# Local attention and a mixture of experts on one core: attention ordered by half batches, expert weight halves kept in DRAM

### Which function is being tuned?

```python
# x: (4, 1024, 128); 16 heads of 8; each token attends to itself and its two neighbours (cyclic)
def attn(x):
    xp = x @ Wp.T + bp
    q, k, v = (xp @ Wq.T + bq) * scale, xp @ Wk.T + bk, xp @ Wv.T + bv      # split into heads
    kn, vn = k[:, idx], v[:, idx]                                            # idx: (s-1, s, s+1)
    p = softmax(einsum('bshd,bsnhd->bshn', q, kn))
    return einsum('bshn,bsnhd->bshd', p, vn).reshape(b, s, d) @ Wo.T + bo

def ffn(x):                                                # 8 experts, the best 2 per token, hidden size 512
    comb = weights_of_top_2(softmax(x @ router_w.T + router_b))              # normalised to 1
    shared = gelu(x @ shared_w1.T + shared_b1) @ shared_w2.T + shared_b2     # all 4096 tokens
    return shared + sum(comb[:, e] * expert_e(x) for e in range(8))

x = x + attn(layernorm(x))
x = x + ffn(layernorm(x))
```

### Which lines change?

The steps of attention are placed one by one in four flat lists, one for each engine, at the grain of half a batch (512 tokens) or of one or two groups of 128 tokens, so that steps of two batches alternate. The high and low parts of the expert weights are written to DRAM (`wx`) and each expert tile loads its weights from there; six raw buffers and three buffers of parts take the place of two raw buffers and `w_all`. Stages get buffers of their own that had shared memory with the transposed activations or with attention. The expert tiles' first-layer weights are fetched two tiles ahead and their rows three, where it was one and two. The reciprocal root of the second layernorm moves from VectorE to GpSimd for three of the four batches. All six shared tiles ahead of the experts now stand behind the projections of the last batch, as the first six in the order of tokens; two of six stood within the last batch's steps.

```diff
+    wx = nc.dram_tensor("expert_weights", (EXPERTS, 2, P, 2 * FF), fp32, kind="Internal").ap()
...
-        w_all = sb("w_all", [P, EXPERTS, 4, FF], fp32r)
...
-        stage = [xt[:, SEQ:SEQ + 4 * FF].rearrange("p (w f) -> p w f", w=4) for xt in (xt_hi, xt_lo)]
-        xs_hi = [xt[:, SEQ + 4 * FF:SEQ + 4 * FF + SLOT] for xt in (xt_hi, xt_lo)]
-        xs_lo = [xt[:, SEQ + 4 * FF + SLOT:SEQ + 4 * FF + 2 * SLOT] for xt in (xt_hi, xt_lo)]
...
+        STAGE = 4 * FF
+        work = sb("work", [P, 2 * STAGE + 4 * SLOT], fp32r)
+        stage = [work[:, k * STAGE:(k + 1) * STAGE].rearrange("p (w f) -> p w f", w=4) for k in range(2)]
+        xs_hi = [work[:, 2 * STAGE + k * SLOT:2 * STAGE + (k + 1) * SLOT] for k in range(2)]
+        xs_lo = [work[:, 2 * STAGE + (2 + k) * SLOT:2 * STAGE + (3 + k) * SLOT] for k in range(2)]
+        RAWS, PARTS = 6, 3
+        w_parts = [work[:, k * 2 * FF:(k + 1) * 2 * FF].rearrange("p (w f) -> p w f", w=2) for k in range(PARTS)]
+        h_sb = sb("h_sb", [P, FC, SLOT])[:, :, :]
+        yt = [sb(f"yt{i}", [P, SLOT])[:, :] for i in range(2)]
+        raw = [h_sb[:, c, :] for c in range(FC)] + yt
+        y_sb = [sb(f"y_sb{i}", [P, SJ, D])[:, :, :] for i in range(2)]
+        xs = [sb(f"xs{i}", [P, SJ, ROW])[:, :, :] for i in range(2)]
...
+        HALF = NEIGH * 512
+        ARENA = 2 * SEQ + 2 * HALF + SEQ + 3 * (SEQ + 2) + NEIGH * SEQ
...
+        weighted = [piece(HALF).rearrange("p (n t) -> p n t", n=NEIGH) for _ in range(2)]
...
+            def load_piece(n):
+                wait(sp, raw_lo, n - RAWS + 1)
+                src = raw_piece(n)[0]
+                to = raw[n % RAWS]
+                if n % 2:
+                    sp.dma_start(to.rearrange("p (c d) -> p c d", c=FC),
+                                 src.rearrange("(c p) d -> p c d", p=P)).then_inc(raw_in[n % RAWS], 16)
+                else:
+                    sp.dma_start(to, src).then_inc(raw_in[n % RAWS], 16)
+            def keep_parts(n):
+                m = n - 2
+                sp.wait_ge(raw_lo, n + 1)
+                sp.dma_start(wx[m // 2, m % 2], w_parts[m % PARTS].rearrange("p w f -> p (w f)").bitcast(fp32))\
+                    .then_inc(w_out[m % PARTS], 16)
             for n in range(WEIGHT_PIECES):
+                load_piece(n)
+                if n - RAWS + 1 >= 2:
+                    keep_parts(n - RAWS + 1)
+            for n in range(WEIGHT_PIECES - RAWS + 1, WEIGHT_PIECES):
+                keep_parts(n)
             sp.wait_ge(ends_known, 1)
...
+            def load_weights(sp, k, par, layer):
+                e = sp.value_load(slot_w[0:1, bass.ds(k, 1)], min_val=0, max_val=EXPERTS - 1)
+                wait(sp, (ex.up, ex.down)[layer], FC * (k - 1))
+                sp.dma_start(stage[par][:, 2 * layer:2 * layer + 2, :].bitcast(fp32),
+                             wx[bass.ds(e, 1), layer].rearrange("a p (w f) -> p (a w) f", w=2))\
+                    .then_inc(ex.w_in[layer][par], 16)
...
+            def load_tile(sp, i, par, half):
+                if runs(i, -2, SLOT_TILES):
+                    load_weights(sp, i + 2, par, 0)
+                if runs(i, -3, SLOT_TILES):
+                    load_rows(sp, i + 3, 1 - par)
                 if runs(i, -1, SLOT_TILES):
+                    load_weights(sp, i + 1, 1 - par, 1)
+            load_weights(sp, 0, 0, 0)
+            load_weights(sp, 0, 0, 1)
+            load_weights(sp, 1, 1, 0)
+            sp.wait_ge(pad_out, 16 * (EXPERTS + 1))
+            for c in range(BATCHES):
+                sp.wait_ge(scattered[c], 16 * 2 * TB)
+            load_rows(sp, 0, 0)
+            load_rows(sp, 1, 1)
+            load_rows(sp, 2, 0)
+            pipeline(sp, SLOT_TILES, 3, 0, load_tile, done=3)
...
+            def scale2(c):
+                pool.wait_ge(stat2, c + 1)
+                link(g.tensor_scalar_add(rstd2[:, :], mv2[:, :, 1], EPS))
+                g.tensor_tensor(rstd2[:, :], rstd2[:, :], half_neg[:, 0:TB], ALU.pow).then_inc(pow2, 1)
...
+            scale1(1)
+            add_bo(0)
+            low_parts(2)
+            scale1(2)
+            low_parts(2)
+            scale1(3)
+            add_bo(1)
+            low_parts(6)
+            add_bo(2)
+            low_parts(5)
+            number_rows(0)
+            scale2(0)
+            add_bo(3)
+            low_parts(3)
+            rows_ready(0)
+            scatter(0, range(0, 3))
+            number_rows(1)
+            scale2(1)
+            scatter(0, range(3, TB))
+            rows_ready(1)
+            scatter(1, range(TB))
+            scale2(2)
+            number_rows(2)
+            rows_ready(2)
+            scatter(2, range(TB))
+            number_rows(3)
+            link(g.memset(pad_rows[:, :, :], 0.0))
+            link(g.memset(pad_rows[:, :, D:D + 1], float(PAD_TOKEN)))
+            g.memset(pad_rows[:, :, D + 1:D + 2], -1.0).then_inc(pad_ready, 1)
+            rows_ready(3)
+            scatter(3, range(TB))
...
+            def high_parts(many):
+                for _ in range(many):
+                    n = next(pieces)
+                    m = n - 2
+                    _, hi, _ = raw_piece(n)
+                    act.wait_ge(raw_in[n % RAWS], 16 * (n // RAWS + 1))
+                    if m >= PARTS:
+                        act.wait_ge(w_out[m % PARTS], 16 * (m // PARTS))
+                    a.activation(hi, raw[n % RAWS], ACT.Copy).then_inc(raw_hi, 1)
...
+            evacuate(0, range(8))
+            norm1_half(1, 0)
+            norm1_half(1, 1)
+            high_parts(3)
+            exp_scores(0)
+            evacuate(1, range(0, 2))
+            high_parts(1)
+            evacuate(1, range(2, 4))
+            probs_high(0)
+            evacuate(1, range(4, 6))
+            high_parts(1)
+            evacuate(1, range(6, 8))
+            norm1_half(2, 0)
+            norm1_half(2, 1)
+            high_parts(10)
+            exp_scores(1)
+            evacuate(2, range(0, 2))
+            probs_high(1)
+            norm1_half(3, 0)
+            evacuate(2, range(2, 4))
+            norm1_half(3, 1)
+            evacuate(2, range(4, 6))
+            transposed2(0, (0,))
+            evacuate(2, range(6, 7))
+            transposed2(0, (1,))
+            evacuate(2, range(7, 8))
+            high_parts(3)
+            evacuate(3, range(0, 8))
+            transposed2(1)
+            exp_scores(2)
+            probs_high(2)
+            act.wait_ge(bias_in, 16 * 3)
+            exp_scores(3)
             load_function(ACT.Gelu_apprx_tanh)
+            probs_high(3)
+            shared_gelu(0)
+            transposed2(2)
+            shared_gelu(1, (0, 1))
+            transposed2(3)
+            shared_out(0)
+            shared_gelu(1, (2, 3))
+            shared_out(1)
+            for i in range(2, SH_BEFORE):
                 shared_gelu(i)
+                shared_out(i)
...
+            def products(b, half):
                 dve.wait_ge(halo_k, b + 1)
+                wait(dve, scores, 2 * (b - 1) + half + 1 if b else 0)
+                v.tensor_tensor(prod[:, :, half * 512:(half + 1) * 512],
+                                q_sb[:, half * 512:(half + 1) * 512].unsqueeze(1).to_broadcast([P, NEIGH, 512]),
+                                neighbours_of(k_sb, half * 512, 512), ALU.mult).then_inc(prod_done, 1)
+            def weigh(c, *groups):
                 dve.wait_ge(halo_v, c + 1)
+                for k in groups:
+                    half, use = k // HALF_GROUPS, GROUPS * c + k
                     dve.wait_ge(spread, use + 1)
+                    wait(dve, y_ready, 2 * (c - 1) + half + 1 if c else 0)
+                    at = (k % HALF_GROUPS) * GT
+                    v.tensor_tensor(weighted[half][:, :, at:at + GT],
                                     spread_at(use)[:, 0:NEIGH * GT].rearrange("p (n t) -> p n t", n=NEIGH),
...
+            products(0, 0)
+            products(0, 1)
+            shift1(2)
+            softmax_shift(0)
+            softmax(0)
+            shift1(3)
+            probs_low(0)
+            weigh(0, 0, 1)
+            products(1, 0)
+            weigh(0, 2, 3)
+            products(1, 1)
+            weigh(0, 4, 5)
+            residual(0, 0)
+            weigh(0, 6, 7)
+            stats2(0, 0)
+            softmax_shift(1)
+            softmax(1)
+            residual(0, 1)
+            stats2(0, 1)
+            probs_low(1)
+            weigh(1, 0)
+            norm2_half(0, 0)
+            norm2_half(0, 1)
+            weigh(1, 1)
+            transposed2(0, 0)
+            weigh(1, 2, 3)
+            transposed2(0, 1)
+            weigh(1, 4, 5)
+            products(2, 0)
+            products(2, 1)
+            residual(1, 0)
+            choose(0)
+            weigh(1, 6, 7)
+            place(0)
+            stats2(1, 0)
+            residual(1, 1)
+            stats2(1, 1)
+            products(3, 0)
+            softmax_shift(2)
+            products(3, 1)
+            norm2_half(1, 0)
```

(245 more changed lines are left out.)

409 lines of the change are left out of this document (94 added, 315 removed).

### Where does the old version spend its time?

How to read it: one execution, slowest core, us unless ns; L and a number is a source line. 1 busy time by engine, 2 the same in 40 slices (tenths; PEclk the granted TensorE clock), 3 DMA queues, 4 the chain that set the end, 5 groups by cost and what they waited for, 6 DMA issues and landing times.

```text
span 426.7 us, 5990 instructions
## 1 busy us (share of the span) xinstructions
PE 330.7 (78%) x1528; PEld 248.5 (58%) x1528; DVE 271.3 (64%) x683; ACT 224.3 (53%) x417; POOL 229.2 (54%) x244
## 2 busy tenths in 40 slices
PE   2667884759889968899639999999999999778300
PEld 1333562446477568578428777777778788556200
DVE  2841774588667877976927666666666666336690
ACT  1263723810632510627437777777878778547630
POOL 2694154075740771777810257666676766765251
PEclk9987996968969968969859999999999999889855
DMA  6605035021130110119953666757667676200961
GB/s 172 157 0 138 10 100 130 18 80 40 55 75 2 44 58 6 52 44 192 219 160 139 224 235 202 254 194 256 227 213 258 216 254 230 94 0 2 331 210 49
DMA packets 48487, 56.95 MB, mean 133 GB/s; under 512 B 5436, under 2 KB 38719, under 8 KB 48464
## 3 DMA queue, kind: packets, MB, share of 16 engines
q1 hardware_dynamic: 42176, 45.75, 34.7%
q0 software_dynamic: 5568, 10.58, 9.3%
q10 hardware_dynamic: 720, 0.36, 0.5%
HBM read 19.59 MB, written 14.78 MB: 81 GB/s over the span
## 4 chain that ended last, share of the span: by engine, by line
PE 47%; DVE 16%; POOL 11%; DMA 8%; ACT 8%; issue 6%; SPq 2%; DVEq 0%; POOLq 0%; ACTq 0%
PE bank L1329 5%; PE bank L1331 5%; PE bank L1330 4%; PE bank L1342 4%; PE bank L1344 4%; PE bank L1343 4%; POOL rows_by_expert L540 4%; DVE x_all L1110 3%; DMA arena<-rows_by_expert 3%; PE bank L1141 3%; DMA raw<-ew_t 3%; PE bank L1309 3%; PE bank L1152 2%; PE bank L1173 2%; PE bank L1315 2%
## 5 line engine op out<-in xcount | busy, mean ns | idle before, releaser
L559 POOL DMA_INDIRECT expert_outputs<-arena,y_row x92 | 95.3, 1036 | 71.3 <-ACT arena L739 47.2
L540 POOL DMA_INDIRECT rows_by_expert<-rows,pos x64 | 66.5, 1039 | 45.1 <-DVE pos L946 26.6
L752 ACT ACTIVATE arena<-bank,b_tile 128x512 f32<-128x512 f32 x92 | 61.9, 703 | 38.1 <-PE bank L1344 36.2
L1094 DVE TENSOR_TENSOR h_lo<-arena,h_hi 128x512 fp32r<-128x512 f32 x92 | 63.3, 695 | 22.7 <-ACT h_hi L754 16.0
L481 POOL TENSOR_TENSOR w_all<-raw,w_all 128x512 fp32r<-128x512 f32 x16 | 24.9, 1565 | 39.7 <-ACT w_all L614 39.6
L1141 PE MATMUL bank<-arena,wcomb 128*128 128x512 f32 x48 | 29.6, 769 | 10.5 <-ACT arena L662 10.5
L1092 DVE CAST h_hi<-arena 128x512 fp32r<-128x512 f32 x46 | 19.8, 430 | 19.6 <-PE bank L1344 19.0
L754 ACT ACTIVATE h_hi<-bank,b_tile 128x512 fp32r<-128x512 f32 x46 | 31.9, 694 | 0.0
L1173 PE MATMUL bank<-attn_sb,arena 128*128 128x128 f32 x192 | 26.4, 301 | 3.6 <-DVE arena L861 3.6
L1173 PEld LDWEIGHTS bank<-attn_sb,arena 128*128 128x128 f32 x192 | 25.3, 214 | 5.5 <-DVE arena L861 5.4
L614 ACT ACTIVATE w_all<-raw 128x512 fp32r<-128x512 f32 x16 | 9.8, 627 | 31.8 <-DMA raw<-ew_t 31.8
(11 more groups left out here) (191 smaller groups left out, 867.7 us busy)
## 6 DMA issues: line engine op xcount, KB each, us to landing
xt_hi<-w_all SPq DMA_DIRECT2D x24, 512.0 KB
xt_lo<-w_all SPq DMA_DIRECT2D x22, 512.0 KB, 3.5
arena<-rows_by_expert SPq DMA_DIRECT2D x23, 260.0 KB
raw<-ew_t SPq DMA_DIRECT2D x16, 256.0 KB, 2.8
arena<-expert_outputs SPq DMA_DIRECT2D x6, 512.0 KB, 6.5
rows_by_expert<-arena SPq DMA_DIRECT2D x9, 260.0 KB, 6.0
x_all<-x SPq DMA_DIRECT2D x4, 512.0 KB, 5.4
x_all<-bo POOLq DMA_DIRECT2D x4, 512.0 KB, 5.4
```

The source lines that it names most:

```text
L540: g.indirect_dma_start(xg[:, :], bass.IndirectOffsetOnAxis(ap=pos[:, c * TB + t:c * TB + t + 1], axis=0), rows[c % 2][:, t, :], None).then ...
L559: g.indirect_dma_start(yg[:, :], bass.IndirectOffsetOnAxis(ap=y_row[par][:, j:j + 1], axis=0), y_sb[par][:, j, :], None, bounds_check=last ...
L752: last = a.activation(h_sb[:, c, :], bank[c][:, :], ACT.Gelu_apprx_tanh, bias=bias)
L1094: v.tensor_tensor(h_lo[:, c, :], h_sb[:, c, :], h_hi[:, c, :].bitcast(fp32), ALU.subtract).then_inc(ph.h_lo, 1)
```

### How long did it take before?

| | |
|---|---|
| time, median of 3 runs (lowest to highest) | 427.57 us (423.64 to 429.62) |
| the profiled execution's own time | 428.4 us |
| its span | 426.7 us |
| busy share of the span: TensorE, VectorE, ScalarE, GpSimd | 78%, 64%, 53%, 54% |
| mean granted TensorE clock | 0.888 of full speed |
| chain of work that ended last: TensorE, VectorE, GpSimd, DMA, ScalarE | 47%, 16%, 11%, 8%, 8% |

### What did the forecast say?

Ahead of the experts the order of steps, not one engine, was taken as the bound. From 427.6 us, 19 us of TensorE idle time and 4 us of row waits came off: about 405 us, range 390 to 426 us.

### What happened to the run time?

Slower: a run takes 5.2% more time than it did.

The changed kernel took 447.66 us (median of 4 runs, 447.47 to 449.26) against 427.63 us for the kernel before: a ratio of 1.0517, 95% interval 1.0465 to 1.0569. It is slower by 20.0 us. The profiled execution has a span of 445.7 us; TensorE, VectorE, ScalarE and GpSimd are busy for 73%, 59%, 51% and 51% of it, at a mean granted clock of 0.878. Times here are medians; one execution of the third experiment (426.62 us) fell into a slower state and is left out, and with it that median would be 422.43 us.

What follows compares the result with a forecast made beforehand.

Steps and rivals of the forecast that it cites:

- What bounds the kernel ahead of the experts: Ahead of the experts, the order of the steps is the bound, no single engine; TensorE idles 38.2 of 180 us.
- Half of TensorE's 38.2 us of idle time would go, some 19 us: From 37 to 217 us, alternating steps of two batches and six raw buffers remove about half of TensorE's idle time.
- The last scatter hides under the shared tiles: Behind the last rank, more shared work covers the last scatter, where TensorE had 7.2 us idle of 27; no separate gain summed.
- the other side: Weight pieces' DRAM-write waits add 20 us, one more shared tile some 7: about 435 us; chance of over 2% slower 0.14.
- Rows fetched a tile earlier: In the expert stage, earlier row fetches remove at most 7.2 us of waiting for rows, of which 4 are counted.

Runs made afterwards that it cites:

- the third experiment: The kernel before with only the change's memory part (expert weight halves in DRAM, own buffers, earlier loads), attention and shared-tile order kept: 420.80 us, ratio 0.9811.

### Why was the prediction wrong?

The forecast was 405 us, faster by 22 us; measured were 447.66 us, slower by 20 us (ratio 1.0517, interval 1.0465 to 1.0569). The main cause of the measured outcome is the serial chain of the shared tiles ahead of the experts: the new order gives tiles 0 to 4 one output bank, so a tile's second layer waits for the addition of the tile before, which VectorE does only after the splits of the next tile. With two banks in turn for tiles 2 to 5, and nothing else altered, the kernel took 434.26 us, 13.4 us less. The rest of the loss against the kernel before is a second, separate one, ScalarE's wait for the DRAM writes of the weight halves: with six buffers of weight parts instead of three the kernel took 441.22 us, 6.4 us less, and with both edits 427.71 us.

**What bounds the kernel ahead of the experts: right.** The order of the steps was named and not an engine, and it was the order that moved the time: with the old order kept and only the memory part taken over (expert weights in DRAM, own buffers, earlier loads) the kernel took 420.80 us, so the new order, as it was written, costs 26.9 us on top of it.

**Half of TensorE's 38.2 us of idle time would go, some 19 us: wrong, in sign.** This term of the sum is the one that failed. From 37 us to the start of the experts the idle time grew to 64.9 us. Up to the last rank it grew from 31.1 us of 153 to 48.8 us of 158, and the last rank came at 195.1 instead of 189.5 us, although less shared work stands ahead of it. From 108 to 149 us, where the kernel before has one shared tile and the first layer of a second among the steps of the attention (TensorE busy 36.3 of 41 us), the new order has TensorE busy for 25.0 of 41 us, at a granted clock of 0.71 instead of 0.92. It waits there for VectorE: 4.5 us for the split of the transposed rows, 4.4 us for the rows of the second layernorm, 4.2 us for the router's choice. The prediction counted idle time as if any closer order would shorten it, and asked neither what work would fill the new gaps nor what the moved reciprocal root would wait for. That the moved shared tiles are why these waits lie open is argued; no run put them back.

**The last scatter hides under the shared tiles: it did, but the shared tiles had no price.** The sum has no term for the shared tiles behind the last rank; the account of the other side names about 7 us for one more of them. The rows of the experts were asked for at 225.4 us, so the scatter was over by then. But the shared tiles followed each other at 10.6 to 12.4 us with one bank, and the first work for the experts began at 243.6 us, when the shared tiles and two table loads were over. This could have been read from the changed kernel: the output bank of tiles 0 to 4 and the wait for all earlier additions stand in two of its lines, where the kernel before gave the last four of its six tiles two banks in turn and began the first layers of two tiles ahead of a second layer.

**Rows fetched a tile earlier: the size came out, by luck.** 4 us were counted out of 7.2 us of waiting for rows, and the experts' stage gained 4.6 us in the changed kernel and 4.5 us (173.0 instead of 177.5 us) in the old order with the new memory part. But 5.6 of the 7.2 us were the wait for the first rows, which no earlier fetch of later rows can shorten. Only 1.6 us of such waits lay within the stage; another 2.7 us came off TensorE's busy time there (167.1 to 164.4 us, at the same mean clock of 0.97), and what took them off was not tested.

**The strongest way to the other side was partly right.** It put the loss into the waits for the writes of the weight halves, some 20 us, and about one more shared tile. The wait is there: ScalarE stood 15.8 us for those writes, and the second batch's exponentials, ready at 61 us, started at 74.1 us. With six buffers of weight parts, where the wait for the writes is gone, they started at 68.0 us and 6.4 us came off the end, a third of the 20. Its time of 435 us was still too low, since it had no term for a shared tile that slows down.

Open are the last 6.9 us between the new order with both edits (two output banks, six buffers of parts; 427.71 us) and the old order with the new memory part (420.80 us). The larger share of the shared tiles behind the last rank fits them, and so does the last rank, which came 4 us later (190.0 and 186.1 us), with the reciprocal root moved to GpSimd as one reason that the trace offers; no run tested either alone.

### What carries over to other kernels?

Before you put independent work behind the step that everything waits for, work out its own chain there: which buffer it hands on, who frees it, and where that step stands in the freeing engine's order. A second output bank was worth 13.4 us here, in an order that had been written out step by step for four engines. Work that stands in gaps no longer fills them once it is moved: ask what will, before you count idle time as a gain. When a change has several parts, time the memory part and the order part alone: here one gained 1 to 3% and the other cost some 27 us.

### What did the runs show of the hardware?

From 108 to 149 us the granted TensorE clock was 0.92 in the kernel before, with TensorE busy for 36.3 us, and 0.71 in the kernel after, with 25.0 us. The two levels are 1.2 and 2.4 GHz, so a large part of that stretch ran at the lower one. Busy time alone doesn't tell the clock: from 223 to 245 us of the kernel after it was 0.92, with TensorE busy for 14.0 of 22 us. What the lower clock costs is only indicated: the two kernels with six buffers of parts run the same order up to the last rank, and one had a clock of 0.87 from 149 to 188 us and placed the last rank at 187.6 us, the other 0.71 from 149 to 190 us and placed it at 190.0 us.

Each switch of ScalarE's function cost 1.28 us in the records, and the next activation began 0.01 us after it. The Trainium skill, "ScalarE: Activation LUTs", section "What ACT_TABLE_LOAD costs", gives about 1283 ns for the load, with which the trace agrees, and about 1380 ns more for a drain, which this trace doesn't show: the load at 240.68 us began 0.02 us after the end of the activation before it. In the kernel before, the two loads ahead of the experts (212.6 and 214.1 us) lay under the wait for the scattered rows; in the changed kernel they came last, and the first work for the experts began 2.9 us after the first of them.

With six buffers of parts the waits for the writes to DRAM were not simply gone: of 15.8 us, 10.2 us came back as waits for the loads of the pieces, where the program loads a raw buffer again only when GpSimd has made the low part of its piece. Whether that order or the transfers themselves took the time was not tested.
